# An LSTM on one core: TensorE's loop body of two steps instead of four, and the copies of h on GpSimd instead of ScalarE

### What is the reference?

```python
xW = jnp.einsum('ntd,dk->ntk', x, Wx) + b
c0 = jnp.zeros_like(h0)
def step(carry, xw_t):
    prev_h, prev_c = carry
    a = xw_t + prev_h @ Wh
    i = jax.nn.sigmoid(a[:, :H])
    f = jax.nn.sigmoid(a[:, H:2 * H])
    o = jax.nn.sigmoid(a[:, 2 * H:3 * H])
    g = jnp.tanh(a[:, 3 * H:])
    next_c = f * prev_c + i * g
    next_h = o * jnp.tanh(next_c)
    return ((next_h, next_c), next_h)
_, hs = jax.lax.scan(step, (h0, c0), jnp.swapaxes(xW, 0, 1))
return x + jnp.swapaxes(hs, 0, 1)
```

### Which lines change?

TensorE's loop body has two steps, and the loop 128 passes. h still has four places, but only places 0 and 2 are written; 1 and 3 hold zeros, and the matmuls still multiply all four. GpSimd copies two h at a time out of them to `hist`, ahead of its weight copy in even steps; ScalarE no longer does. VectorE waits for this copy before it writes the first place again.

```diff
-    BODY = 4
-    W = BODY * N
+    BODY = 2
+    KEPT = 4
+    W = KEPT * N
...
-        h = sb("h", [P, NC, BODY, N])
+        h = sb("h", [P, NC, KEPT, N])
...
+        def place(t):
+            return KEPT // BODY * (t % BODY)
...
         def preact(t, bank, count):
-            at = N * ((t - 1) % BODY)
+            at = N * place(t - 1)
...
+            def keep_h(group):
+                for c in range(NC):
+                    pool.wait_ge(h_ready[c], BODY * (group + 1) + 1)
+                blk, at = divmod(BODY * group - LEAD, BLOCK)
+                if at == 0 and blk < NBLK - 1:
+                    pool.wait_ge(h_turned, blk + 1)
+                for c in range(NC):
+                    new = h[:, c, 0:KEPT:KEPT // BODY, :]
+                    if blk < NBLK - 1:
+                        last = nc.gpsimd.tensor_copy(hist[:, :, c, :, at:at + BODY], new.rearrange("p t (q e) -> p q e t", q=NQ))
+                    else:
+                        last = nc.gpsimd.tensor_copy(hist_last[:, c, :, at:at + BODY], new.rearrange("p t n -> p n t"))
+                last.then_inc(hist_ready, 1)
...
                 pool.wait_ge(h_ready[1], t + 1)
+                if t and t % BODY == 0:
+                    keep_h(t // BODY - 1)
                 if t % BLOCK == 0 and 0 < t < T - BLOCK:
...
-            def keep_h(group):
-                for c in range(NC):
-                    act.wait_ge(h_ready[c], BODY * (group + 1) + 1)
...
             for t in range(T):
-                if t and t % BODY == 0:
-                    keep_h(t // BODY - 1)
                 forget(t, 0)
...
-                dve.wait_ge(hist_ready, BLOCK // BODY * blk + 1)
+                dve.wait_ge(hist_ready, (BLOCK * blk + LEAD) // BODY)
...
-            def recur(c, q, to, z0=0, z1=BODY):
+            def recur(c, q, to, z0=0, z1=KEPT):
...
-                z = (s - 1) % BODY
+                z = place(s - 1)
...
-                recur(0, O, 1, *((1, BODY) if s == 0 else (0, s)))
+                recur(0, O, 1, *((1, KEPT) if s == 0 else (0, place(s))))
```

More of the change, by code:

```diff
@@ L249, in _ @@
                     copied.then_inc(piece_go, 1)
+            keep_h(T // BODY - 1)
         @block.scalar
@@ L329, in _ @@
                     seed(t + 1, late).then_inc(seeded, 1)
-            keep_h(T // BODY - 1)
             act.wait_ge(last_ready, 1)
@@ L382, in hidden @@
                         dve.wait_ge(hist_ready, t // BODY)
-                    nc.vector.tensor_tensor(h[:, c, t % BODY, :], o_gate[:, c, :], tanh_c[:, c, :], ALU.mult
+                    nc.vector.tensor_tensor(h[:, c, place(t), :], o_gate[:, c, :], tanh_c[:, c, :], ALU.mult
                                             ).then_inc(h_ready[c], 1)
@@ L398, in _ @@
             nc.vector.memset(hist[:, :, :, :, :], 0.0).then_inc(zeros_set, 1)
-            nc.vector.memset(h[:, :, 0:BODY - 1, :], 0.0).then_inc(zeros_set, 1)
+            for lo, hi in ((0, place(-1)), (place(-1) + 1, KEPT)):
+                nc.vector.memset(h[:, :, lo:hi, :], 0.0).then_inc(zeros_set, 1)
             dve.wait_ge(x_turned, 1)
@@ L407, in _ @@
             for c in range(NC):
-                nc.vector.tensor_scalar(h[:, c, BODY - 1, :], turn_ps[:, H0_AT + N * c:H0_AT + N * (c + 1)], 1.0, None,
+                nc.vector.tensor_scalar(h[:, c, place(-1), :], turn_ps[:, H0_AT + N * c:H0_AT + N * (c + 1)], 1.0, None,
                                         ALU.mult).then_inc(h_ready[c], 1)
@@ L414, in _ @@
             dve.wait_ge(bias_set, 2)
-            dve.wait_ge(zeros_set, 9)
+            dve.wait_ge(zeros_set, 10)
             dve.wait_ge(pads_set, 3)
@@ L420, in _ @@
             nc.vector.memset(states_of(1), 0.0).then_inc(zeros_set, 1)
-            dve.wait_ge(zeros_set, 10)
+            dve.wait_ge(zeros_set, 11)
             dve.wait_ge(wh_loaded, 16 * NC)
```

### Where does the old version spend its time?

The page is one execution under the profiler, slowest core; times in us unless marked ns, Lnnn a source line. Parts: engine busy times, 40 slices in busy tenths (PEclk is TensorE's granted clock), DMA queues, the critical chain, the costliest instruction groups (busy, mean ns, idle before and its releaser), DMA issues.

```text
span 487.8 us, 72963 instructions
## 1 busy us (share of the span) xinstructions
PE 473.6 (97%) x33339; PEld 412.3 (85%) x33339; DVE 316.6 (65%) x1733; ACT 351.5 (72%) x2693; POOL 100.3 (21%) x410
## 2 busy tenths in 40 slices
PE   8689999999999999999999999999999999999995
PEld 7578888888888888888888888888888888888884
DVE  1456666666666676666767666676766667666664
ACT  1357777777777777777777777777777777777774
POOL 5011212221122211222122121222212222121120
PEclk9979999999999999999999999999999999999998
DMA  5000001000000000000000000000000000000000
GB/s 199 8 9 10 13 13 18 10 9 10 9 9 11 9 11 9 10 10 9 11 9 10 9 9 10 10 10 11 10 10 10 9 9 9 10 1 8 12 5 16
DMA packets 41183, 7.17 MB, mean 15 GB/s; under 512 B 40125, under 2 KB 40621, under 8 KB 41133
## 3 DMA queue, kind: packets, MB, share of 16 engines
q1 hardware_dynamic: 40612, 5.07, 6.7%
q10 hardware_dynamic: 520, 1.66, 1.0%
HBM read 4.60 MB, written 2.10 MB: 14 GB/s over the span
## 4 chain that ended last, share of the span: by engine, by line
PE 93%; DMA 2%; ACT 2%; issue 1%; DVE 0%; ACTq 0%; SPq 0%; DVEq 0%
PE gates_ps L453 71%; PE proj_ps L486 21%; DMA x_rows<-in_x_dram 1%; DMA wx<-in_L_cond_Wx_dram 1%; ACT tanh_c L299 0%; ACT scan L291 0%; ACTq L253 0%; ACT hist L277 0%; DVE h L383 0%; PE gates_ps L517 0%; ACT f_gate L287 0%; ACT o_gate L295 0%; ACT xproj_first L310 0%; ACT gates_ps L266 0%; PE turn_ps L446 0%
## 5 line engine op out<-in xcount | busy, mean ns | idle before, releaser
L453 PEld LDWEIGHTS gates_ps<-h,wh 128*32 128x32 f32 x32768 | 324.7, 109 | 55.9 <-DVE h L383 49.0
L453 PE MATMUL gates_ps<-h,wh 128*32 128x32 f32 (+1 forms) x32768 | 353.6, 193 | 6.7 <-issue 4.7
L287 ACT ACTIVATE f_gate<-gates_ps 128x8 f32<-128x8 f32 x512 | 90.7, 177 | 102.2 <-PE gates_ps L453 102.2
L241 POOL COPY wx_piece<-wx 128x128 f32<-128x128 f32 x256 | 78.1, 305 | 343.8 <-DVE h L383 343.0
L486 PE MATMUL proj_ps<-xT,wx_piece 128*128 128x128 f32 x512 | 125.6, 327 | 0.0
L371 DVE TENSOR_TENSOR scan<-f_gate,states 128x8 f32<-128x8 f32 x256 | 44.0, 172 | 98.7 <-ACT f_gate L287 98.6
L291 ACT ACTIVATE scan<-gates_ps 128x16 f32<-128x16 f32 x512 | 98.8, 193 | 3.8 <-PE gates_ps L453 0.2
L383 DVE TENSOR_TENSOR h<-o_gate,tanh_c 128x8 f32<-128x8 f32 x512 | 85.9, 168 | 24.1 <-ACT o_gate L295 0.2
L266 ACT COPY gates_ps<-xproj 128x48 f32<-128x48 f32 x472 | 96.9, 205 | 0.0
L486 PEld LDWEIGHTS proj_ps<-xT,wx_piece 128*128 128x128 f32 x512 | 76.5, 188 | 10.5
L375 DVE TENSOR_TENSOR_SCAN turn_ps<-scan 128x24 f32<-128x24 f32 x256 | 55.5, 217 | 22.8 <-ACT scan L291 0.8
(11 more groups left out here) (52 smaller groups left out, 60.9 us busy)
## 6 DMA issues: line engine op xcount, KB each, us to landing
rows<-in_x_dram SPq DMA_DIRECT2D x240, 8.0 KB, 1.7
out_dram<-rows SPq DMA_DIRECT2D x240, 8.0 KB
wx<-in_L_cond_Wx_dram ACTq DMA_DIRECT2D x2, 512.0 KB, 5.1
wh<-in_L_cond_Wh_dram ACTq DMA_DIRECT2D x1, 512.0 KB, 6.3
wh<-in_L_cond_Wh_dram SPq DMA_DIRECT2D x1, 512.0 KB, 4.6
rows<-in_x_dram SPq DMA_DIRECT2D x16, 2.0 KB
out_dram<-rows SPq DMA_DIRECT2D x16, 2.0 KB
rows<-in_x_dram SPq DMA_DIRECT2D x16, 6.0 KB
```

The lines of the kernel that those rows point to most:

```text
L241: copied = nc.gpsimd.tensor_copy(wx_piece[t % BODY][:, :], wx[:, c, P * m:P * (m + 1)])
L287: nc.scalar.activation(f_gate[:, c:c + 1, :], preact(t, 2 * c, 1), ACT.Sigmoid).then_inc(f_ready[c], 1)
L453: last = nc.tensor.matmul(gates_ps[U * a:U * (a + 1), bank, at:at + N * (z1 - z0)], wh[:, c, col:col + U], h[:, c, z0:z1, :].rearrange("p ...
```

### How fast was the old version?

| what | before |
|---|---|
| time, median of 3 runs (lowest to highest) | 490.62 us (490.27 to 491.03) |
| the profiled execution: its time / its span | 489.64 us / 487.8 us |
| mean granted TensorE clock | 0.99 |
| busy: PE, PEld, DVE, ACT, POOL | 97%, 85%, 65%, 72%, 21% |
| chain that ended last: PE gates_ps L453, PE proj_ps L486 | 71%, 21% |
| chain that ended last: ACT hist L277 | 0% |
| ACT copies to hist (L277) | 24.6 us in 122 copies, 247 ns each |
| POOL copies to wx_piece (L241) | 78.1 us in 256 copies, 305 ns each |
| instruction DMA, queue 8 | 4 packets, 0.07 MB |

### What happened to the run time?

New time over old: 0.9934, so faster.

The changed kernel took 486.28 us (median of nine runs, 485.54 to 488.55) beside 489.9 us for the kernel before (nine runs, 487.92 to 491.03). The ratio is 0.9934, with a 95% interval of 0.9918 to 0.9951: faster by about 0.66%, or 3.2 us.

The account below looks back on a forecast made before the run. The prediction took a steady step of 1.79 us, set by TensorE's gate matmuls, projection matmuls and the next h, as the bound. Sum: 490.6 - 5.4 + 0.8 = 486.0 us, range 484.2 to 489.8.

Parts of the forecast that it names:

- That the stalls are code arriving: TensorE's first loop pass: unexplained idle (1.92 and 1.52 us in third and fourth steps) read as code arriving first time.
- That 5.4 us are saved: TensorE's first pass: three steps take 10.78 us against 5.37; second step's stall stays, two others go, saving up to 5.4.
- That moving ScalarE's copies frees nothing: Steady step of 1.79 us: ScalarE's copies of h have 0% of the chain of waits, so moving them frees almost nothing.
- That twice as many loop ends hide: TensorE's loop ends, twice as many, should stay hidden while TensorE waits for h; no cost in the sum.
- That GpSimd loses 0.8 us: Even steps: copies before the weight copy delay the projection's release, up to 0.25 us in 14 xT steps; 0.8 taken.

### Why was the prediction right, and which term was off?

The main cause of the measured gain is code: with a loop body of two steps instead of four TensorE has only half as many instructions to run for the first time. Before, it stood still three times in its first pass (1.24, 1.92 and 1.52 us, with no wait that the profile shows), and after the change once (1.52 us); the third to fifth steps took 5.38 us instead of 10.78.

- That the stalls are code arriving. This held. With the loop written twice, the same work stalled again for 1.47 us at the first pass of the second copy, in the middle of the run, and the three steps around it took 8.15 instead of 5.37 us; the times came back to those of the kernel before (ratio 0.9998). The DMA queue that carries instructions moved 4 packets before the change and with two copies, 2 after it, and in both kernels of 4 one packet starts ahead of each stall. In the kernel before, the stalls are about 128 pairs of a weight load and a matmul apart, 256 instructions. The Trainium skill, "Runtime: NRT & Kernel Launch", section "Instruction fetch mechanics", says that instructions are refilled in 16 KiB blocks of 256; the spacing and the packets agree. It calls the cost of crossing a block mostly hidden; here the stalls in the first passes of the six traces took 1.0 to 2.2 us each, on the critical engine, so the measurement decides.
- That 5.4 us are saved. The term was right, 5.40 us in the profiled executions, of which 3.44 are the two stalls gone; the rest is mainly matmuls that were slower before. In the kernel before, the granted clock was 1.00 from 15 to 24.3 us and 0.50, the lower level of 1.2 GHz, from 24.4 to 31.2: TensorE had stood still twice (1.24 and 1.92 us) before it fell, and 100 matmul records then took 1.60 us, where 128 take 1.37 at the upper level of 2.4 GHz. After the change it was 1.00 from 13 to 31 us. This part varies: with the copies put back on ScalarE the one stall that is left was followed by a fall too (0.91 on the mean from 13 to 31 us).
- That moving ScalarE's copies frees nothing. This held. With the copies back on ScalarE and the body of two steps the gain stayed (ratio 0.9902); with the copies moved alone and the body of four the kernel was slower (ratio 1.0127).
- That twice as many loop ends hide. This held: the steps stay at 1.79 us.
- That GpSimd loses 0.8 us, by releasing the projection late in the 14 steps in which it also copies xT. The size was off, these steps lost 1.8 us, and so was the mechanism in most of them. The weight load of the projection waited visibly for GpSimd's signal only three times (1.0 us in all, the longest 0.5), and only in two steps did that set the next step (0.35 and 0.20 us). In the typical one of these steps 0.12 us go to VectorE: its product of f and c, both in SBUF, took 0.26 us instead of 0.17 beside GpSimd's copy of xT, and the scan behind it 0.24 instead of 0.21. The product lies on the chain to h, and TensorE waits for h. The same product for the other half, with c in PSUM, stayed at 0.14 us. With GpSimd's copies moved behind the release, or off GpSimd, the product took 0.17 us there again and the excess fell from 2.05 to 0.65 and 0.22 us. The Trainium skill, "SBUF — State Buffer", section "SBUF: two separate sides", says that a VectorE operation with two SBUF inputs and a GpSimd operation that reads SBUF exclude each other on a shared port pair. The traces agree: the long products end 0.02 to 0.03 us after a GpSimd copy, and those with an input in PSUM are spared.

The sum came out at 486.0 beside 486.28 us measured. That it is so close is partly luck. The kernel before was itself 0.7 us faster in the later runs (489.9 beside 490.62), so the gain was 3.2 us by the ratio where 4.6 were forecast; the GpSimd term accounts for 1.0 of that difference.

### What carries over to other kernels?

Code that an engine runs for the first time can be a cost on the critical engine: look in the first pass of a loop for idle time that nothing releases, and count instructions between the stalls. A shorter loop body is worth its saved stalls once, not per pass, and a second copy of a loop pays them again. Before work is moved to GpSimd, lay its copies beside VectorE's operations with two SBUF inputs on the timeline: a shift of 0.07 us decided whether they met, and where they met the chain got longer though GpSimd itself was mostly idle.

### What did the runs show of the hardware that was not expected?

- Work given to an engine that is idle three quarters of the time (GpSimd, 24% busy) made the kernel some 6 us slower: with the copies of h on GpSimd and the body of four steps, VectorE's product reached 328 ns instead of 172 beside GpSimd's copies, and almost every fourth step became longer by 0.05 to 0.2 us.
- After a single stall of TensorE of about 1.5 us the granted clock was 1.00 in the changed kernel, 0.91 with the copies back on ScalarE (means from 13 to 31 us) and 0.81 behind the stall at 250 us with the loop written twice (mean from 249 to 258 us). What decides it stays open.
